# Two samples in a matmul for the first part of the last chunk's pair products, and a rearranged tail, in a recommendation tower

## The edit

The early part of the last chunk's products now also takes two samples in one matmul: 64 weight columns (two samples of 32 slots, the slots of the late tables cleared by a memset) and 2 x 18 moving columns, in three pieces of 14, 14 and 4 groups of samples; the first two write the banks of `wide`, the third a bank of `tp`. The last transposes into that bank wait until the third piece is copied out. The low columns and the dense rows are placed in other quadrants of `pairs`, so that the copies of the late part take two tiles at once in two of the four quadrants. The second region of the third chunk has its low columns staged first and its other columns copied afterwards, with 12 copies on each engine where there were 8. The order of the program moves: layer 1 of the second chunk is in one piece, layer 2 of the third chunk is split around the last transposes, layer 3 of the third chunk comes behind layer 2 of the last, and the filler in front of the third transposes is 4 matmuls where it was 8.

```diff
+MOVED_SETS = ((1, 4), (5, 7), (8, 10))
...
+    j = [first <= upper <= last for first, last in MOVED_SETS].index(True)
+    return j, moved_row(j, features) + lower, upper - MOVED_SETS[j][0]
+
+
+def moved_row(j, features):
+
+    return features - 1 if j == 0 else features - 1 - QUADS
...
+    STAGED = LASTC - 1
...
+    PER_BANK = BANK // (2 * (LATE - 1))
+    EARLY_PARTS = [(a, min(a + PER_BANK, BLOCKS)) for a in range(0, BLOCKS, PER_BANK)]
...
+        def parted_out(copy, c, h, strips):
+
+
+            for s in strips:
+                found = products(h, F - 1)[QUAD * s:QUAD * s + F - 1]
+                columns_out(copy, c, h, s, found[:, :, LOW:F - 1], slice(0, TILES), (0, QUADS - 1))
+                columns_out(copy, c, h, s, found[0:MOVED, :, LOW:F - 1], slice(0, TILES - 1), range(1, QUADS - 1))
+                last = columns_out(copy, c, h, s, found[:, :, LOW + QUADS * (TILES - 1):F - 1],
+                                   slice(TILES - 1, TILES), range(1, QUADS - 1))
+            return last
...
-        def early_out(copy, h, strips):
+        def early_bank(part):
+
+            return wide[:, part, :] if part < 2 else tp[:, 1, :, :].rearrange("p t b -> p (t b)")
+
+        def early_products(part, s, count):
+
+            g0, g1 = EARLY_PARTS[part]
+            found = early_bank(part)[:, 0:(g1 - g0) * 2 * (LATE - 1)].rearrange("p (g u n) -> p g u n", u=2, n=LATE - 1)
+            return found[QUAD * s:QUAD * s + count, :, s % 2, :]
+
+        def early_samples(part, s):
+
+            g0, g1 = EARLY_PARTS[part]
+            b0 = s // 2 * 2 * BLOCKS + s % 2
+            return slice(b0 + 2 * g0, b0 + 2 * g1 - 1, 2)
+
+        def early_stage_out(copy, part, s):
+
+            return copy(stage[:, LASTC % 2, :, early_samples(part, s)],
+                        early_products(part, s, LOW)[:, :, 0:LOW].rearrange("p g r -> p r g"))
+
+        def early_out(copy, part, strips):
 
             for s in strips:
-                last = columns_out(copy, LASTC, h, s, products(h, LATE - 1)[QUAD * s:QUAD * s + LATE - 1, :, LOW:LATE - 1],
-                                   slice(0, TILES - LATE_TILES))
+                found = early_products(part, s, LATE - 1)
+                for j in range(QUADS):
+                    last = copy(pairs[QUAD * j:QUAD * j + LATE - 1, LASTC, 0:TILES - LATE_TILES, early_samples(part, s)],
+                                found[:, :, LOW + j:LATE - 1:QUADS].rearrange("p g r -> p r g"))
             return last
...
-        def late_out(copy, r, strips):
-
-            count = F - 1 if r == TILES - 1 else MOVED
+        def late_out(copy, tiles, quadrants, strips):
+
+            r0, r1 = tiles
+            count = F - 1 if r1 == TILES else MOVED
             found = wide[:, 0, 0:BLOCKS * 2 * LATE_COLUMNS].rearrange("p (g u n) -> p g u n", u=2, n=LATE_COLUMNS)
             for s in strips:
                 b0 = s // 2 * 2 * BLOCKS + s % 2
-                for j in range(QUADS):
-                    last = copy(pairs[QUAD * j:QUAD * j + count, LASTC, r, b0:b0 + 2 * BLOCKS - 1:2],
-                                found[QUAD * s:QUAD * s + count, :, s % 2, QUADS * (r - TILES + LATE_TILES) + j])
+                for j in quadrants:
+                    n = QUADS * (r0 - TILES + LATE_TILES) + j
+                    last = copy(pairs[QUAD * j:QUAD * j + count, LASTC, r0:r1, b0:b0 + 2 * BLOCKS - 1:2],
+                                found[QUAD * s:QUAD * s + count, :, s % 2, n:n + QUADS * (r1 - r0 - 1) + 1:QUADS]
+                                .rearrange("p g r -> p r g"))
             return last
...
-            for j in range(QUADS):
-                top = QUAD * (j + 1)
-                sp.dma_start(pairs[top - DROWS:top, :, TILES - 1, :],
-                             dense[j].rearrange("d (c b) -> d c b", c=CHUNKS)).then_inc(s_dense, 16)
+            for r in range(TILES):
+                sp.dma_start(pairs[P - DROWS:P, :, r, :],
+                             dense[r].rearrange("d (c b) -> d c b", c=CHUNKS)).then_inc(s_dense, 16)
...
-                for j in range(MOVES):
-                    u0, u1 = PER_QUADRANT * j, min(PER_QUADRANT * (j + 1), LOW)
-                    at = QUAD * j + MOVED
-                    sp.dma_start(pairs[at:at + u1, c, 0:u1 - u0, :],
-                                 stage[0:u1, c % 2, u0:u1, :]).then_inc(s_moved[c % 2], 16)
+                for j, (first, last) in enumerate(MOVED_SETS):
+                    at = QUAD * j + moved_row(j, F)
+                    sp.dma_start(pairs[at:at + last, c, 0:last - first + 1, :],
+                                 stage[0:last, c % 2, first - 1:last, :]).then_inc(s_moved[c % 2], 16)
...
-                    if c < LASTC:
+                    if c < STAGED:
                         sp.wait_ge(s_pairs[e], REGIONS * (c + 1))
                     else:
-                        sp.wait_ge(s_stage[e], 1)
+                        sp.wait_ge(s_stage[e], c - STAGED + 1)
+                        if c < LASTC:
+                            sp.wait_ge(s_pairs[e], REGIONS * c + 1)
                 move(c)
...
+                        if bank == 1:
+                            for e in range(2):
+                                pe.wait_ge(s_pairs[e], REGIONS * LASTC + 2)
...
+            def early_gram(part):
+
+                if part == 0:
+                    for bank in range(2):
+                        pe.wait_ge(s_emb[bank], (EARLY_GROUPS + 1 - bank) // 2)
+                    pe.wait_ge(s_padded, 2)
+                if part < 2:
+                    for e in range(2):
+                        pe.wait_ge(s_pairs[e], REGIONS * (LASTC - 1) + part + 1)
+                g0, g1 = EARLY_PARTS[part]
+                columns = 2 * (LATE - 1)
+                for g in range(g0, g1):
+                    for u in range(QUADS // 2):
+                        last = nc.tensor.matmul(early_bank(part)[2 * QUAD * u:2 * QUAD * (u + 1),
+                                                                 (g - g0) * columns:(g - g0 + 1) * columns],
+                                                two_samples(u, g, 0, QUAD).rearrange("d o t -> d (o t)"),
+                                                two_samples(u, g, 1, LATE), start=True, stop=True)
+                last.then_inc(s_gram, 1)
...
+                if c == STAGED:
+                    for e in range(2):
+                        pe.wait_ge(s_pairs[e], REGIONS * (c + 1))
...
-            layer1(1, h1_order(1)[0:2])
+            layer1(1, h1_order(1))
             transposes(14)
-            layer1(1, h1_order(1)[2:4])
+            layer2(1, (0, 1))
             gram(2, 0, 0)
-            layer2(1, (0, 1))
+            layer2(1, (2, 3))
             gram(2, 0, 1)
-            layer2(1, (2, 3))
+            transposes(15)
             gram(2, 1, 0)
-            transposes(15)
+            layer3(1)
             gram(2, 1, 1)
-            layer3(1)
             transposes(16)
-            keep_busy(2, 8)
+            keep_busy(2, 4)
             transposes(17)
-            gram(3, 0, 0)
-            gram(3, 0, 1)
-            gram(3, 1, 0)
-            gram(3, 1, 1)
+            early_gram(0)
+            early_gram(1)
+            early_gram(2)
             layer1(2, h1_order(2)[0:2])
             transposes(18)
             layer1(2, h1_order(2)[2:4])
-            layer2(2)
+            layer2(2, (0, 1))
             last_transposes()
-            layer3(2)
+            layer2(2, (2, 3))
             late_gram(0)
             late_gram(1)
             pe.wait_ge(s_moved[LASTC % 2], moved_count(LASTC))
             for e in range(2):
-                pe.wait_ge(s_pairs[e], REGIONS * CHUNKS)
+                pe.wait_ge(s_pairs[e], REGIONS * LASTC + len(EARLY_PARTS))
             for o in h1_order(LASTC):
                 bank_free(LASTC, o)
                 layer1_tiles(LASTC, o, range(TILES - LATE_TILES))
...
             layer2(LASTC)
+            layer3(2)
             layer3(LASTC)
...
-            def early_stage(h):
-                dve.wait_ge(s_gram, LASTC * REGIONS + h + 1)
-                if h == 0:
+            def staged(c, h):
+                dve.wait_ge(s_gram, c * REGIONS + h + 1)
+                for s in (0, 1):
+                    last = stage_out(nc.vector.tensor_copy, c, h, s, F - 1)
+                last.then_inc(s_stage[0], 1)
+
+            def parted(c, h):
+                parted_out(nc.vector.tensor_copy, c, h, (0, 1)).then_inc(s_pairs[0], 1)
+
+            def early_stage(part):
+                dve.wait_ge(s_gram, LASTC * REGIONS + part + 1)
+                if part == 0:
                     dve.wait_ge(s_moved[LASTC % 2], moved_count(LASTC - 2))
                 for s in (0, 1):
-                    last = stage_out(nc.vector.tensor_copy, LASTC, h, s, LATE - 1)
-                if h == REGIONS - 1:
+                    last = early_stage_out(nc.vector.tensor_copy, part, s)
+                if part == len(EARLY_PARTS) - 1:
```

(93 more changed lines are left out.)

## The computation

```python
e = jnp.stack([tbl_0[ids[:, 0]], ..., tbl_26[ids[:, 26]]], axis=1)   # (512, 27, 128)
z = jnp.einsum('bnd,bmd->bnm', e, e)[:, i, j]      # i, j = triu_indices(27, k=1): 351 pairs
h = jnp.concatenate([z, dense_ctx], axis=1)        # (512, 367)
h = jnp.maximum(h @ W_top1 + b_top1, 0.0)          # 367 -> 512
h = jnp.maximum(h @ W_top2 + b_top2, 0.0)          # 512 -> 256
y = h @ W_top3                                     # 256 -> 1
```

## The kernel as it stood

| what | before |
|---|---|
| median of 3 runs | 118.11 us (116.85 to 119.1) |
| the profiled execution, its own time | 116.68 us |
| its span in the profile | 114.9 us |
| granted TensorE clock, mean over the span | 0.97 |
| TensorE busy | 105.1 us, 92% |
| VectorE busy | 72.9 us, 63% |
| ScalarE busy | 52.3 us, 46% |
| GpSimd busy | 71.1 us, 62% |

### Profiler output for the unedited kernel

The page is one execution under the profiler, slowest core; times in us unless marked ns, Lnnn a source line. Parts: engine busy times, 40 slices in busy tenths (PEclk is TensorE's granted clock), DMA queues, the critical chain, the costliest instruction groups (busy, mean ns, idle before and its releaser), DMA issues.

```text
span 114.9 us, 3948 instructions
## 1 busy us (share of the span) xinstructions
PE 105.1 (92%) x1696; PEld 90.0 (78%) x1696; DVE 72.9 (63%) x175; ACT 52.3 (46%) x143; POOL 71.1 (62%) x75
## 2 busy tenths in 40 slices
PE   4999999999999979999997999799896599979892
PEld 4666786887887968999886997699686499959890
DVE  0889999999998898307647664131980665130922
ACT  4180636717806950206937572311971652120921
POOL 2777778787787777777767777777776750000000
PEclk9999999999999999999999999999999557999999
DMA  2994987739654239712222212211222130000000
GB/s 32 284 268 99 238 208 234 201 70 285 144 170 104 56 56 379 258 47 60 69 51 58 74 47 56 74 46 51 63 57 60 49 73 19 0 0 6 0 0 3
DMA packets 4929, 11.63 MB, mean 101 GB/s; under 512 B 2128, under 2 KB 2308, under 8 KB 4784
## 3 DMA queue, kind: packets, MB, share of 16 engines
q1 hardware_dynamic: 2736, 6.92, 20.7%
q0 software_dynamic: 2176, 4.46, 15.5%
HBM read 11.24 MB, written 0.00 MB: 98 GB/s over the span
## 4 chain that ended last, share of the span: by engine, by line
PE 76%; DVE 6%; issue 6%; POOL 5%; DMA 3%; ACT 1%; POOLq 0%; DVEq 0%
PE acc L403 22%; PE acc L446 12%; PE wide L488 11%; PE acc L514 7%; PE tp L459 5%; POOL rows L383 5%; PE acc L556 5%; PE wide L504 3%; PE wide L395 3%; DMA rows<-in_tbl_dram,idx 3%; DVE pairs L311 3%; PE acc L571 2%; DVE low L679 2%; PE acc L576 2%; PE acc L564 2%
## 5 line engine op out<-in xcount | busy, mean ns | idle before, releaser
L383 POOL DMA_INDIRECT rows<-in_tbl_dram,idx x68 | 70.3, 1035 | 21.8 <-issue 19.5
L669 DVE TENSOR_SCALAR onehot<-wanted,rownum 125x1024 fp32r<-125x1024 f32 x40 | 27.4, 749 | 1.1 <-ACT wanted L794 1.1
L403 PE MATMUL acc<-onehot,high 125*128 125x512 f32 x48 | 19.6, 440 | 0.1
L273 DVE COPY pairs<-wide 26x64 f32<-26x64 f32 (+1 forms) x64 | 13.3, 208 | 9.9 <-PE wide L488 9.1
L446 PE MATMUL acc<-onehot,high 125*128 125x256 f32 x64 | 17.1, 302 | 0.7 <-DVE low L679 0.7
L488 PE MATMUL wide<-embT 128*26 128x26 f32 (+1 forms) x1024 | 14.7, 191 | 3.1 <-issue 2.4
L403 PE MATMUL acc<-onehot,low 125*128 125x512 f32 x48 | 17.4, 393 | 0.0
L488 PEld LDWEIGHTS wide<-embT 128*26 128x26 f32 (+1 forms) x1024 | 12.1, 103 | 6.2 <-issue 4.7
L514 PE MATMUL acc<-pairs,w_sb 128*128 128x128 f32 x112 | 16.0, 301 | 0.4 <-DVE pairs L311 0.4
L446 PE MATMUL acc<-onehot,low 125*128 125x256 f32 x64 | 15.8, 282 | 0.0
L273 ACT COPY pairs<-wide 26x64 f32<-26x64 f32 (+1 forms) x64 | 12.7, 198 | 6.6 <-PE wide L488 5.7
(11 more groups left out here) (46 smaller groups left out, 93.9 us busy)
## 6 DMA issues: line engine op xcount, KB each, us to landing
table<-in_tbl_dram SPq DMA_DIRECT2D x10, 448.0 KB
rows<-in_tbl_dram,idx POOLq DMA_INDIRECT x68, 3.1
w_sb<-in_w_dram SPq DMA_DIRECT2D x1, 1024.0 KB, 4.9
table<-in_tbl_dram SPq DMA_DIRECT2D x10, 52.0 KB
w_sb<-in_w_dram SPq DMA_DIRECT2D x1, 512.0 KB, 6.4
pairs<-in_dense_dram SPq DMA_DIRECT2D x4, 8.0 KB
pairs<-stage SPq DMA_DIRECT2D x4, 4.5 KB
pairs<-stage SPq DMA_DIRECT2D x4, 9.0 KB
```

What stands on the lines that cost most here:

```text
L273: last = copy(pairs[QUAD * j:QUAD * j + rows_of.shape[0], c, tiles, b0:b0 + REGION], rows_of[:, :, j:j + QUADS * (tiles.stop - tiles.start ...
L383: pool.indirect_dma_start(row(c, t), None, gathered[t - K], bass.IndirectOffsetOnAxis(ap=idx[:, c, t - K:t - K + 1].bitcast(U32), axis=0), ...
L403: return nc.tensor.matmul(acc[:, pick_bank(p, t), :], part[:, p % 2, t, k, :], onehot[:, (HOT[p] + k) % HOTBUFS, t, :], start=start, stop= ...
L669: nc.vector.tensor_scalar(onehot[:, n % HOTBUFS, 0:WIDTH[p], :], wanted[:, p % 2, 0:WIDTH[p], :], rownum[:, k:k + 1], None, ALU.is_equal). ...
```

## On the chip

Change in run time: -4.3%.

| | before | after |
|---|---|---|
| median, first comparison | 118.19 us (116.85 to 119.1, 4 runs) | 112.60 us (112.42 to 113.02, 4 runs) |
| ratio | | 0.957, 95% interval 0.948 to 0.965 |
| median, repeated on another chip | 117.74 us (115.28 to 119.55, 18 runs) | 113.80 us (112.55 to 114.36, 6 runs) |
| ratio, repeated | | 0.981, 95% interval 0.967 to 0.995 |
| span in the profile | 114.9 us | 110.7 us |

The kernel became faster, by 5.6 us between the medians of the first comparison and by 3.9 us between those of the second. The ratios leave out runs more than 1.5% above the fastest of their kernel; of the 18 runs of before in the second comparison that leaves only two (115.28 and 115.67 us), so that the repeated ratio rests on the low end of before, where the gain is about 2 us, and its interval doesn't settle whether the gain is over 2%.

A forecast was written before the change was run, and what follows sets the result against it. GpSimd sets a floor until the last gathers land; behind the last chunk's third transposes TensorE sets the time. Savings 1.6 + 1.9 + 1.2 + 0.5 - 0.2 = 5.0 us, just at the gathers' floor; likeliest 113.6 us, between 111.9 and 116.2.

The forecast's parts named there:

- The early products get shorter: Last chunk's early products on TensorE: 64 matmuls without a hole take 4.2 us instead of 5.86, saving 1.6 us.
- The clock holds because of the form: Half of layer 1 behind the early products: with the late products' 64-column shape the clock stays up, saving 1.9 us.
- Three in ten that the clock falls through less filler: Ahead of the third transposes: TensorE idles some 2 us longer, early products double in part, 1.5 to 2 us return: 115.2.
- Layer 2 around the last transposes, layer 3 to the end: Ahead of the late products: hiding the 0.64 us wait and moving layer 3 (0.60) saves 1.2 us, 0.2 given back.
- Late copies, 0.5: Late copies fall from 16 to 12 per engine, 3.17 to about 2.35 us; layer 1's wait for the last tile goes, 0.5.
- What was said to lie beside the gathers: Third chunk's two additional copies per strip, the memset and the third bank's wait: beside the gathers, no term in the sum.
- the sum: Total saving on TensorE's tail: 1.6 + 1.9 + 1.2 + 0.5 - 0.2 = 5.0 us, just at the gathers' floor.
- The range: Whole kernel: likeliest 113.6 us, between 111.9 and 116.2; faster by over 2% 0.86, within 2% 0.10, slower 0.04.
- The way to slower: Clock low from early products to last transposes: about 5.2 us over full clock instead of 1.9 saved, ending near 120.
- Its first term: In the way to slower: the early products take 8.4 us at the low clock.

## Afterwards

### Why the prediction was right

The forecast was 113.6 us (111.9 to 116.2) for a kernel that took 118.11; it takes 112.6 in the first comparison and 113.8 in the repeated one. The main cause of the gain is that TensorE's path behind the third transposes of the last chunk is shorter: from the first early product to the end of the span the two traces of before take 28.1 and 27.6 us, the two of after 22.6 and 24.3. Early products are the part of the last chunk's pair products that needs no table of the last group.

Of the 4.4 us between these means, 1.25 us lies between the early and the late products and 0.5 us in the late copies and layer 1 of the last chunk; both are there in every trace of the changed kernel. Another 1.3 us is the half of layer 1 behind the early products, which ran wholly or partly at the low clock in both traces of before (3.71 and 2.79 us) and at full clock in both of after (1.98). The early products give 1.0 us in the mean: 1.5 us or more in the trace at full clock (3.93 against 5.46 and 5.86) and nothing in the other (5.48). The remaining 0.4 us is mostly a second low stretch in the second trace of before. So a part of over 2 us goes with the clock and changes from run to run. The few executions with a mean clock of 1.00 point the same way: 115.31 and 115.28 us for before (one of 13 runs on one chip and one of 18 on another) and 112.55 for after (one of ten) are 2.7 us apart. That the time came out near the forecast although one of its reasons was wrong, as shown below, is partly luck.

- **The early products get shorter: right at full clock only.** Forecast 4.2 us for 5.86; measured 3.93 at clock 1.00, but 5.48 when the clock fell, against 5.86 and 5.46 in the two traces of before. And the saving is the hole, a stretch in which TensorE stands still. The 128 narrow matmuls run at about 12 ns a record while they run (0.76 us for 64), and then TensorE stands still for 1.1 us, or 1.7 when they alone were put back (114.76 us for that kernel), after 153 and 161 records. When they were cut into four quarters with other matmuls between, they took 3.2 us in all with no hole, and the kernel took 114.64 us beside 113.80 for the changed one, with nothing merged. That the narrow records overlap, 12 ns apart though each is listed for 190 ns, agrees with the Trainium skill, "TensorE: Matmul & The Clock Gate", Part 3, by which matmuls at different column tiles of the array run at the same time. Why the run stops is not settled: the trace calls it issue and names no engine.
- **The clock holds because of the form: wrong, though its number came out in the first trace.** The prediction argued that the late products, of the same 64 weight columns, ran at clock 1.00, so the early ones would; it took 1.9 us for that, and the half of layer 1 did go from 3.71 to 1.98 us, in the second trace too, as the low stretch there ended before it. But a second trace of the changed kernel has 0.50 in its early products, which then take 5.48 us; so has the one with layers 2 and 3 put back; and with each early matmul cut in two, 64 weight and 18 moving columns, the clock stayed at 0.50 for 17 us with TensorE listed busy throughout, and the kernel took 123.75 us. What brings the fall in the changed kernel is most likely TensorE's idle time ahead of them: with 12 filler matmuls in place of 4 ahead of the third transposes and 8 more behind them, four of six runs had a mean clock of 1.00, against one in ten without (that kernel was no faster, 114.85 us). Idle time alone doesn't decide it: with 2.0 us idle between the filler and the early products the clock held, with 2.2 us it fell in two traces, and in the first trace of before it fell at 89.5, in the run of narrow matmuls itself, behind 0.8 us. In the two-sample form the low clock costs more than in the narrow one, whose quarter took 0.76 us at clock 0.50.
- **Three in ten that the clock falls through less filler, 1.5 to 2 us: the price was right, the chance was not.** It costs 1.55 us (5.48 against 3.93). One of the changed kernel's ten runs has a mean clock of 1.00; all others have a low stretch, and of the two traces one has it there. Yet the times of single runs don't follow it: in the first comparison the run at 1.00 took 112.55 us and two at 0.985 took 112.42 and 112.66, and other parts of a run scatter by as much (the tail starts at 86.80 and 88.86 in the two traces of before). The idle time that less filler and the new order add was put at some 2 us; the traces show 1.2 and 1.4 us, of which the four matmuls left out are 0.9 (1.95 us of filler before, 1.06 after). The Trainium skill, "TensorE: Matmul & The Clock Gate", Part 1, says that what releases the clock gate is recent activity, and that the moment of the change varies between runs of the same kernel, as it is not tied to the kernel's start; the traces agree that it varies, and more widely: of two traces of one kernel the first has no fall in the tail and the second falls at 88.3. So one trace shows one draw.
- **Layer 2 around the last transposes, layer 3 to the end: 1.2 less 0.2, right.** That stretch went from 5.71 to 4.45 us, and with both put back it took 5.68, with 0.2 us less at the end. What was missed is that with the wait and the nearly empty layer 3 ahead of the late products the low clock also came into what follows: in three of four traces with layer 3 there the clock fell in the late products or in the last layer 1 (layer 1 took 5.1 to 5.8 us in place of 3.9 to 4.4), in none of six without. With these layers put back the kernel took 115.42 us, 1.6 to 2.8 us more than the changed one's 113.8 and 112.6, which were not taken beside it; its trace has a tail 2.6 us longer than the second one of the changed kernel, 1.0 from these layers and 1.5 from the clock in the last layer 1. That the one invites the other is a correlation over ten traces, and a filler in that place was not tried.
- **Late copies, 0.5: right.** 12 copies in 2.50 us in place of 16 in 3.17, and layer 1 of the last chunk from 4.39 to 3.86 us. No run changed these copies alone; the size is read from the traces.
- **What was said to lie beside the gathers: half wrong, 0.5 to 1.0 us.** The prediction put the additional copies of the third chunk at nothing. ScalarE's copies grew from 8 to 12 and stand ahead of its copy of the third transposes, which were done at 86.91 and copied from 87.48 (from 1.0 us after they were done in the second trace). In two traces in which the gathers held these transposes back for over 2 us, ScalarE was done in time and nothing was lost. The delay took back part of what the sum held, which came out near because the early products did a little better. Staging the low columns of that chunk first, on the other hand, was needed: with only the early products changed, layer 1 waited 0.53 us for that move.
- **The range** held both medians. The way to slower (clock low from the early products to the last transposes) did not come in the changed kernel. Its price was added up wrongly: its own terms, 4.2 us in the early products, 1.9 and 1.8 in the halves of layer 1 and 0.9 in half of layer 2, make 8.8 us over full clock and not 5.2. Its first term was also too large. At 50 ns a record the 128 records take 6.4 us (an estimate from the record time at 1.2 GHz) and not 8.4.

### What to carry to other kernels

Look for where a long run of short matmuls stands still: with the products cut into quarters and other matmuls in between, the hole went without any change of their form. A stage that waits with little work for TensorE costs its own time and may cost the next stage half its clock, so count both when one is moved or filled. And don't book a clock that one trace granted: take a second trace of the same kernel first, as the term was 0 in one trace of the changed kernel and 1.55 us in the next.

### What the runs showed of the hardware

- Products of 64 weight columns took 30.7 ns a record at full clock with 36 moving columns (3.93 us for 128) and 30.0 with 16 (3.84 us); at 1.2 GHz they took about 50 ns with 18 and with 36. The moving columns, in this range, cost next to nothing. Narrow ones (18 by 18, four strips in turn) took about 12 ns a record at either clock.
- TensorE can be listed busy all the time and stay at 1.2 GHz: 17 us, of which 12 with 64 weight and 18 moving columns and then layer 1 and transposes; the 3.9 us with 36 moving columns ran at 2.4 GHz throughout in three traces of five.
- A run of 128 narrow matmuls (256 records) stood still for 1.12 and 1.70 us after 153 and 161 records in two traces, and in several short gaps in a third, with no engine named as the cause.
- The early gathers of GpSimd scatter: two of them took 8.4 us in one execution and about 2 in another. The last gather of the first was issued at 97.89, against 92.70 to 93.72 in the nine other traces, and the tail moved with it.
